# New step lists for the local attention layers and the stages behind them, and five idle products in the last attention of an eight-core transformer kernel

## The chip, the cores and the metric

The kernel runs on the 8 cores of one Trainium2 chip. Each core has five engines that run their own instruction lists: TensorE (PE, matrix products into PSUM; weight loads are shown apart as PEld), VectorE (DVE), ScalarE (ACT), GpSimd (POOL) and SyncE (SP, which here only issues DMA transfers). Engines wait for one another through semaphores. The time is device microseconds of the slowest core; no core waits for another, so every core's time is its own.

## The reference, cut to what matters

Four batches of 512 tokens of width 128, fp32. Two cores share a batch: both compute everything up to the last block on all 512 tokens, and in the last block each computes 256 queries.

```python
x = x + L0_xattn(norm(x), ctx)      # 16 heads, 77 context tokens
x = x + L0_ffn(norm(x))             # experts choose tokens
x = x + L1_xattn(norm(x), ctx)
x = x + L1_ffn(norm(x))             # six layers: local attention + gated feed forward
x = x + L2_xattn(ctx, ctx, norm(x)) # cross attention, one head
x = x + L2_ffn(norm(x))             # mixture of 8 experts, top 2, GELU
x = x + L3_xattn(norm(x), ctx)
x = x + L3_ffn(norm(x))             # conv, 16-head attention, experts with ReLU

# one layer of L1_ffn
q, k, v = split(shift_tokens(x) @ Wqkv)       # 16 heads of 64
q, k = rotate(l2norm(q) * qs), rotate(l2norm(k) * ks)
x = softmax(q @ k.T * 8, window 32 back) @ v @ Wo + x
a, gate = split(layernorm(shift_tokens(x)) @ W1 + b1)
x = a * gelu(gate) @ W2 + b2 + x
```

## The kernel before, in words

**Units and steps.** The six local layers are cut into two streams (halves of the tokens) and two groups of 8 heads: 24 units u, in which u//2 is layer and stream and u%2 the group. The work of a unit is cut into steps, and each engine takes its steps in a list written out by hand. `ORDER` holds one period of the list, that is two units, as unit offset, letter, number: in `2P9` it is step P9 of the unit 2 above the period's first. `steps` plays it 13 times, shifted by two units each; steps of units that do not exist are dropped. `END` holds what follows, with the unit written out: the last units' attention, and then the two cross attentions (`x` and `y`), the gates of the experts (`g`), their broadcast (`h`) and the expert products (`m`, on VectorE `w`) for the two halves 0 and 1 of the tokens. Since a semaphore orders the parts, a list can be permuted without changing what is computed.

**What the letters are.** On TensorE: P0 to P3 project q and k (L1008), P4 and P5 the values, P6 to P9 transpose the rotated q and k (L1017); S scores of two heads (L953, L960); T transposes of the probabilities (L970); C probabilities times values (L987); F0 output projection (L1028), F1 to F3 layer norm (L117, L122, L129), F4 to F6 first feed-forward product (L1044, L1045), F7 second (L1049). On ScalarE: P0 to P3 squares (L1102), P4 and P5 copies of the values (L1106), P6 to P9 copies of the transposes (L1116), R a square root (L1095), X the exponential (L1059), T copies of transposed probabilities (L1064), D copies of C (L1069), F1 and F3 layer norm (L135, L136, L1082), F4 to F6 the GELU (L1086). A change between exponential, root and GELU costs a table load. On VectorE: P rotation and sum of squares (L1180, L1183, with the reciprocal L1188 after P3), S maximum and subtraction (L1138, L1142), E sum and reciprocal (L1145, L1147), F0 and F7 residual additions (L1197, L1214, L1216), F2, F3 layer norm (L140, L150), F4 to F6 the gate (L1209), and N, four table builds (L1162) that do work only where the next unit begins a layer. On GpSimd: P additions (L1251), K scaling of q and k by the root (L1258), X scaling of the probabilities (L1238), F2 a power (L145).

**Waits that matter here.** P2 and P3 on TensorE wait until VectorE has rotated P0 and P1 (two PSUM banks). T waits for GpSimd's X and for ScalarE's copy of the T before (`p_nrm`, `p_pte`). C0 waits for the copies of T0 and T1, C1 for those of T2 and T3. P6 to P9 wait for GpSimd's K0 to K3, and P8 and P9 for the copies of P6 and P7. P0 waits for the copies of P9 of the unit before and, where the stream's input is new, for F7 on VectorE. S of n waits for VectorE's S of n-1. R on ScalarE waits for VectorE's P3.

**Behind the layers.** On VectorE `0v0` builds constants and waits for the context parameters and for ten small transfers, the last of which is `c_rank` (semaphore `moe_loaded`); SP issues them after the last projection. `0z0` adds a half of the layers' result to X, for which the first cross step `0x0` waits. `0x1` on ScalarE is the exponential of the cross attention, `0g1` that of the gate, `m` the GELU of the experts.

**Last attention.** `H_ORDER` is such a list for the last block: X computes scores of two heads (L1744, 32 rows of weights, two banks in turn), of which VectorE takes the maximum (M, L1864); T transposes the maxima (L1755), A subtracts them from the queries (L1857), K computes the scores again in transposed form (L1775), ScalarE takes the exponential (L1824), P sums with the values (L1791), V computes the values (L1731, L1732), S and R divide, W is the output product (L1802), O copies the core's own part of X. `keep_warm` (L161) issues products of two constants that nobody reads.

Of the kernel before, what the change touches and what calls it, by code (L numbers as in the profile page):

```python
# [25 lines left out]
P = 128  # L26
NCORES, BATCHES = 8, 4
T, S2 = 512, 77
# [32 lines left out]
def build(nc, a, out):  # L61

    with ExitStack() as ctx:
        def sb(name, shape, dt=F32):
            return ctx.enter_context(nc.sbuf_tensor(name, shape, dt))
# [6 lines left out]
        X = sb("X", [P, T])  # L72
# [84 lines left out]
        def keep_warm(pe, n, bank=0):  # L157


            for _ in range(n):  # L160
                pe.matmul(PS[:, bank, 0:P], CENTER, CENTER, start=True, stop=True)  # L161
# [627 lines left out]
        def l1x_pool(pool):  # L789
# [63 lines left out]


        ORDER = {
# [7 lines left out]
        }  # L863

        END = {
# [16 lines left out]
        }  # L882

        def steps(engine):
# [752 lines left out]
        def late_pool(pool, b, what, n):  # L1637
# [9 lines left out]
            else:  # L1647
# [30 lines left out]
        K_BANK, Q_BANK, V_BANK, PV_BANK3, TURN_BANK = 4, 5, 6, 7, 6  # L1678


        H_ORDER = {
# [3 lines left out]
        }  # L1685

        def h_steps(engine):
# [10 lines left out]
        def l3f_tensor(pe):  # L1698
# [8 lines left out]
            pe.wait_ge(h_own, 3)  # L1707
            pe.matmul(PS[:, Q_BANK, 0:TQ], WQKV3[:, 0, :], H_OWN, start=True, stop=True).then_inc(h_proj, 1)
            for what, n in h_steps("pe"):
                {"V": l3f_values, "X": l3f_max, "T": l3f_turn, "K": l3f_scores, "P": l3f_pv, "S": l3f_sums, "W": l3f_out}[what](pe, n)  # L1710
            keep_warm(pe, 2, bank=3)
            l3f_sums(pe, 1)
            keep_warm(pe, 11, bank=3)
# [14 lines left out]
        def l3f_values(pe, i):  # L1728
            for t in range(2 * i, 2 * i + 2):
                o = PS[:, V_BANK, t * P:(t + 1) * P]  # L1730
                pe.matmul(o, H_C1[:, t * P:(t + 1) * P], WQKV3[:, 2, :], start=True, stop=False)  # L1731
                mm = pe.matmul(o, ONEROW[:, :], BV3, start=False, stop=True)  # L1732
            mm.then_inc(h_proj, 1)

        def l3f_max(pe, n):
            m, t, s0 = max_pair(n)
# [465 lines left out]
```

## Time and profile before

| | us |
|---|---|
| median of 3 runs (lowest, highest) | 855.77 (855.51, 857.18) |
| the profiled execution | 855.69 |
| its span on the slowest core (7) | 853.9 |
| spans of the eight cores | 843.7 to 853.9 |
| busy of PE, DVE, ACT, POOL | 772.0, 575.9, 518.6, 376.2 |

The profile is of one execution on the slowest core. Busy shares tell little in this kernel, since its stages have different limits. Read for each stage what the waiting engine waits for, and which of these waits lies on the chain that ended last. TensorE's products overlap and their ends are modelled, so a start is worth more than an end.

### The profile page before, as it was taken

To read this page: it belongs to the slowest core of one execution; us is meant where nothing else is said; L and a number is where in the kernel's file an instruction comes from. 1 tells how busy PE (TensorE), PEld (TensorE's weight loads), DVE (VectorE), ACT (ScalarE), POOL (GpSimd) and SP (SyncE) were. 2 spreads that over 40 slices of the span, in tenths; PEclk is the share of its full clock that TensorE was granted. 3 is DMA by queue.
4 is the path that set the end of the run, shared out by engine and by line. 5 is a ranking of instruction groups with operands and counts; after the bars stand their busy time and mean duration, and the time that the engine had idled before them with its cause. 6 is when DMAs were issued, how large, how long until landed. Compare 5 with 4: busy or idle time off the path is not lost.

```text
span 853.9 us, 18473 instructions; the slowest of 8 cores (843.7 to 853.9 us)
## 1 busy us (share of the span) xinstructions
PE 772.0 (90%) x7174; PEld 524.6 (61%) x7174; DVE 575.9 (67%) x1173; ACT 518.6 (61%) x945; POOL 376.2 (44%) x472
## 2 busy tenths in 40 slices
PE   7799897799899999989898999899968999999998
PEld 5574394356565656556565666556656788765677
DVE  2839645688878887888788878878763534346432
ACT  1535313477777777777777877777753566534443
POOL 3416304675657574857575756666623000000000
PEclk9999989899999999999999999999989999997999
DMA  7500000132104111311221121111062000400000
GB/s 196 176 2 0 1 2 0 25 88 57 26 27 113 56 27 49 90 57 26 66 72 57 26 82 57 57 51 51 20 170 99 2 0 1 161 38 1 2 1 6
DMA packets 21553, 43.52 MB, mean 51 GB/s; under 512 B 7677, under 2 KB 10972, under 8 KB 20060
## 3 DMA queue, kind: packets, MB, share of 16 engines
q1 hardware_dynamic: 21468, 42.36, 17.0%
q8 instruction: 57, 0.93, 0.4%
q14 instruction: 28, 0.23, 0.1%
HBM read 31.21 MB, written 0.13 MB: 37 GB/s over the span
## 4 chain that ended last, share of the span: by engine, by line
PE 53%; DVE 22%; issue 9%; ACT 8%; POOL 6%; SPq 1%; DMA 1%; DVEq 0%; POOLq 0%; ACTq 0%
PE PS L1008 8%; DVE ARENA L1180 7%; PE PS L1496 5%; PE PS L1507 5%; PE PS L987 4%; PE PS L161 4%; POOL ARENA L1258 3%; PE PS L970 2%; DVE ARENA L1183 2%; PE PS L1044 2%; PE PS L1017 2%; PE PS L129 2%; PE PS L1744 2%; PE PS L1045 2%; POOL ARENA L1251 2%
## 5 line engine op out<-in xcount | busy, mean ns | idle before, releaser
L1251 POOL TENSOR_TENSOR ARENA<-ARENA 128x256 f32<-128x256 f32 x192 | 135.3, 728 | 86.3 <-DVE ARENA L1180 86.2
L1008 PE MATMUL PS<-WQKV,Y 128*128 128x512 f32 x288 | 151.9, 630 | 10.7 <-DVE ARENA L1180 6.1
L145 POOL TENSOR_TENSOR LN_R<-LN_S,NHALF 128x2 f32<-128x2 f32 (+1 forms) x32 | 22.1, 696 | 253.6 <-DVE LN_S L140 253.5
L1180 DVE TENSOR_TENSOR ARENA<-PS,ARENA 128x1024 f32<-128x1024 f32 x96 | 117.1, 1220 | 8.7 <-ACT ARENA L1102 8.2
L1238 POOL TENSOR_TENSOR ARENA<-ARENA 128x384 f32<-128x384 f32 x96 | 78.4, 827 | 61.7 <-DVE ARENA L1147 61.7
L1258 POOL TENSOR_TENSOR ARENA<-ARENA 128x512 f32<-128x512 f32 x96 | 98.4, 1051 | 2.0 <-ACT ARENA L1095 1.1
L1102 ACT ACTIVATE ARENA<-PS 128x512 f32<-128x512 f32 x96 | 57.3, 597 | 60.7 <-PE PS L1008 60.7
L1008 PEld LDWEIGHTS PS<-WQKV,Y 128*128 128x128 f32 x288 | 47.1, 190 | 49.4 <-issue 22.2
L1064 ACT ACTIVATE ARENA<-PS 128x512 f32<-128x512 f32 x96 | 57.6, 600 | 24.6 <-PE PS L970 24.6
L1017 PE MATMUL PS<-IDF,ARENA 128*128 128x128 f32 x384 | 58.6, 287 | 11.7 <-ACT ARENA L1116 8.2
L1527 ACT ACTIVATE ARENA<-PS,M_B 128x256 f32<-128x256 f32 x96 | 45.1, 474 | 33.6 <-PE PS L1496 33.4
L1145 DVE TENSOR_REDUCE ARENA<-ARENA 128x4 f32<-128x384 f32 x96 | 52.1, 543 | 19.5 <-ACT ARENA L1059 19.3
L1183 DVE TENSOR_REDUCE ARENA<-ARENA 128x8 f32<-128x512 f32 x96 | 64.9, 676 | 0.0
L1138 DVE TENSOR_REDUCE ARENA<-PS 128x4 f32<-128x384 f32 x96 | 51.9, 541 | 13.6 <-PE PS L960 12.2
L1142 DVE TENSOR_TENSOR ARENA<-PS,ARENA 128x384 f32<-128x384 f32 x96 | 53.6, 558 | 10.4 <-DVE ARENA L1138 0.9
L1017 PEld LDWEIGHTS PS<-IDF,ARENA 128*128 128x128 f32 x384 | 42.4, 143 | 23.3 <-POOL ARENA L1258 17.3
L970 PEld LDWEIGHTS PS<-IDF,ARENA 64*128 64x128 f32 x768 | 32.0, 139 | 40.2 <-issue 24.5
L1507 PE MATMUL PS<-ARENA,MOEW 128*128 128x256 f32 x192 | 55.6, 379 | 0.7 <-ACT ARENA L1527 0.4
L970 PE MATMUL PS<-IDF,ARENA 64*128 64x64 f32 x768 | 44.8, 236 | 11.1 <-ACT ARENA L1064 10.6
L987 PEld LDWEIGHTS PS<-ARENA,MOEW 128*64 128x64 f32 x1536 | 47.7, 138 | 10.5 <-ACT ARENA L1064 8.9
L1116 ACT ACTIVATE ARENA<-PS 128x512 f32<-128x512 f32 x96 | 51.9, 594 | 2.5 <-PE PS L1017 2.2
L987 PE MATMUL PS<-ARENA,MOEW 128*64 128x64 f32 x1536 | 52.7, 224 | 0.4 <-ACT ARENA L1069 0.4
(339 smaller groups left out, 1558.0 us busy)
## 6 DMA issues: line engine op xcount, KB each, us to landing
WQKV<-L1F_qkv SPq DMA_DIRECT2D x12, 768.0 KB, 5.2
MOEW<-MOEW SPq DMA_DIRECT2D x36, 256.0 KB, 3.3
MOEW<-L2F_w SPq DMA_DIRECT2D x4, 1024.0 KB, 8.0
MOEW<-L3F_w SPq DMA_DIRECT2D x4, 1024.0 KB, 7.5
WO<-L1F_wo SPq DMA_DIRECT2D x6, 512.0 KB
W<-L1F_w SPq DMA_DIRECT2D x6, 341.0 KB
MOEW<-MOEW SPq DMA_DIRECT2D x12, 128.0 KB, 3.2
MOEW<-L0F_g SPq DMA_DIRECT2D x1, 1024.0 KB, 8.5
```

The lines of the kernel that those rows point to most:

```text
L970: mm = pe.transpose(PS[:, PT_BANK + r, sub(c, QS)], L_P[n][half(r), c // NTS, c % NTS, :], IDF[half(r), half(r)])
L987: mm = pe.matmul(PS[half(v), PV_BANK + n, j * TS + t * P + r * QS:j * TS + t * P + (r + 1) * QS], values, L_PK[2 * n + j][:, r, v, t, :], ...
L1008: pe.matmul(PS[:, proj_bank(p), :], tokens(i % NS)[:, t * P:(t + 1) * P], W_QKV[:, g, q, :], start=True, stop=True).then_inc(p_proj, 1)
L1017: mm = pe.transpose(PS[:, proj_bank(j), h * P:(h + 1) * P], L_QK[j][:, h * P:(h + 1) * P], IDF[:, :])
L1064: act.activation(L_PK[n].rearrange("p r v t n -> p r (v t n)"), PS[:, PT_BANK:PT_BANK + 2, 0:2 * NTS * QS], ACT.Copy).then_inc(p_pte, 1)
L1102: act.activation(L_SQ[p % 2], PS[:, proj_bank(p), :], ACT.Square).then_inc(p_sq, 1)
L1180: dve.tensor_tensor(L_T12[p % 2].rearrange("p k (h d) -> p k h d", h=8), raw, both, ALU.mult).then_inc(p_t12, 1)
L1183: dve.tensor_reduce(L_SS[:, 8 * p:8 * p + 8], L_SQ[p % 2].rearrange("p (h d) -> p h d", h=8), AX, ALU.add).then_inc(p_ss, 1)
L1238: pool.tensor_tensor(seen(n), seen(n), by_query(L_RS[n]), ALU.mult).then_inc(p_nrm, 1)
L1251: ins = pool.tensor_tensor(qk[:, :, v, :], t1[:, :, v, :], t2[:, :, 1 - v, :], ALU.add)
L1258: pool.tensor_tensor(qk, qk, along(L_RN[:, 8 * p:8 * p + 8], DH), ALU.mult).then_inc(p_qk, 1)
L1507: pe.matmul(PS[:, ACC_BANKS[e % 2], 0:TS], M_W2[:, e, c, :], M_H[g % NH_RING], start=c == 0, stop=c == NC - 1).then_inc(m_down, 1)
```

## The change

The lists of all four engines are replaced, in `ORDER`, `END` and `H_ORDER`, and a helper for the idle products is added. `ORDER` now begins at another point of the same cycle. To compare, here is one period as it is played in the middle of the layers, written from P0 of unit 10 (the parts after `...` are the same on both sides):

```
PE   before 10P0 10P1 8T1 8T2 10P2 10P3 9S1 8T3 8C0 8C1 10P4 10P5 9S2 10P6 10P7 9S3 9T0 10P8 10P9 9T1 10S0 11P0 ...
PE   after  10P0 8T1 10P1 8T2 10P2 8C0 10P3 8T3 9S1 8C1 10P4 10P5 9S2 10P6 10P7 9S3 10P8 10P9 9T0 10S0 9T1 11P0 ...
PE   before (later) 10F6 10S3 11P8 11P9 10F7     after 10F6 11P8 10S3 11P9 10F7
ACT  before 10P0 10P1 8T1 8T2 10P2 10P3 8T3 9X0 10R 10P4 8D0 10P5 9X1 9X2 10P6 10P7 9T0 10P8 10P9 9X3 9T1 11P0 8D1 9T2 11P1 9T3 11P2 9D0 9D1 11P3 ...
ACT  after  10P0 8T1 10P1 8T2 9X0 10P2 10P3 8D0 8T3 10R 10P4 10P5 9X1 10P6 10P7 9X2 10P8 10P9 9T0 9X3 8D1 9T1 11P0 9T2 11P1 9T3 9D0 11P2 9D1 11P3 ...
DVE  before 9S1 9E0 9S2 9E1 9E2 9S3 9E3 10S0 11P0 to 11P3 10F0 10S1 10F2 12N 10F3 10S2 10F4 10E0 10E1 10F5 ...
DVE  after  9S1 9E0 9S2 9E1 9S3 9E2 10S0 9E3 11P0 to 11P3 10F0 12N 10F2 10S1 10F3 10E0 10S2 10F4 10E1 10F5 ...
POOL before 10K0 10K1 9X0 10K2 10K3 9X1     after 10K0 10K1 10K2 10K3 9X0 9X1
```

The last units and what follows, first part of each list (`u` two-digit units of the layers, one digit the later stages):

```
PE   before 22F7 22T0 23S0 22T1 22T2 23S1 22T3 22C0 22C1 23S2 23S3 23T0 0x0 23T1 0x1 23C0 0x2 23T2 0x3 23T3 0x4 23C1 0x5 0x6 0x7 0g0 24F0 0g1 0g2 24F1 0g3 24F2 0m0 0m1 24F3 0m2 24F4
PE   after  22F7 22T0 23S0 22T1 22T2 23S1 22C0 23S2 22T3 23T0 23S3 22C1 0x0 0x1 23T1 0x2 0x3 23T2 0x4 23C0 0x5 23T3 0x6 0x7 23C1 0g0 0g1 24F0 0g2 0m0 0m1 24F1 0m2 24F2 0m3 0g3 24F3 0m4 0m5 24F4
ACT  before 0g0 24F1 0g1 0m0 24F3 0m1 0m2 0m3 0m4 24F4     after 0g0 0m0 0m1 24F1 0m2 0m3 0g1 24F3 0m4 0m5 24F4
DVE  before 22F5 0v0 22F6 22S3 22E2 22E3 23S0 22F7 23S1 0z0 23E0 23S2 23E1 23S3 23E2 23E3 0x0 0x1
DVE  after  22F5 22F6 22S3 22E2 22F7 22E3 23S0 23S1 23E0 23S2 0v0 0z0 23E1 23S3 0x0 23E2 0x1 23E3 0x2
```

Further back, the places of `0h`, `1x`, `1g`, `0y`, `1y` among the expert products move by a few steps; on GpSimd `0v0` goes from behind `0x0` to ahead of `1y0`. The last attention and the helper:

```diff
         H_ORDER = {
-            "pe": "V0 X0 X1 V1 X2 X3 X4 T0 X5 X6 K0 X7 K1 X8 ... K14 K15 W0 P12 P13 P14 P15",
-            "dve": "M0 M1 M2 M3 M4 A0 M5 M6 M7 M8 M9 A1 M10 M11 M12 A2 M13 M14 E0 M15 O1 A3 R0",
+            "pe": "V0 X0 X1 Z0 V1 X2 X3 Z1 X4 Z2 T0 Z3 X5 X6 K0 Z4 X7 K1 X8 ... K14 K15 P12 P13 W0 P14 P15",
+            "dve": "M0 M1 M2 M3 M4 A0 M5 M6 M7 M8 M9 A1 O1 M10 M11 M12 A2 M13 M14 E0 M15 A3 R0",
         }
...
+        def l3f_warm(pe, n):
+            keep_warm(pe, 1, bank=PV_BANK3)
```

## Rows read from the trace of the kernel before

**Rows 1.** The cores: span and mean granted clock of TensorE.
```profile
core 3: 851.0 us, clock 0.978
...
core 7: 853.9 us, clock 0.972
```

**Rows 2.** Windows by stage: busy us of each engine, clock, DMA.
```profile
617.00:654.00 37.00, 26.77 (x381) 19.92 (x381) 20.04 (x52) 19.00 (x37) 14.71 (x20) 0.91 0.40 116
761.00:806.00 45.00, 45.00 (x362) 26.29 (x362) 25.24 (x27) 22.37 (x44) 0.00 (x0) 0.85 0.01 1
```

**Rows 3.** Chain of waits, local layers: start, us, what.
```profile
422.92 1.22 DVE ARENA L1180
...
452.10 1.53 DVE ARENA L1162 x2
```

**Rows 4.** Waits of TensorE, 200 to 600 us: total us, times, longest.
```profile
PE PS L970 <- ACT ARENA L1064: 8.7, 10, 0.9
PE PS L1017 <- ACT ARENA L1116: 6.7, 9, 0.7
```

**Rows 5.** L1162, table builds: duration ns min/median/max, first and last start.
```profile
L1162 DVE TENSOR_TENSOR ARENA<-ROPE,QKS x24: 417/420/1267, 135.3 to 534.9; 128x256 f32<-128x256 f32 x24
```

**Rows 6.** Timeline of VectorE: F3 of an even and of an odd period.
```profile
451.33 2.28 DVE L1162 TENSOR_TENSOR ARENA<-ROPE,QKS 128x256 f32<-128x256 f32 x4
453.65 0.42 DVE L150 TENSOR_TENSOR ARENA<-LN_C,PS 128x256 f32<-128x256 f32 x1
...
494.61 0.42 DVE L150 TENSOR_TENSOR ARENA<-LN_C,PS 128x256 f32<-128x256 f32 x1 [1.58 <-PE PS L129]
```

**Rows 7.** TensorE's timeline in one period: start, us, line, [idle before <-releaser].
```profile
421.05 1.96 PE L1008 MATMUL PS<-WQKV,Y 128*128 128x512 f32 x4 [0.49 <-issue]
...
424.27 0.46 PE L970 MATMUL PS<-IDF,ARENA 64*128 64x64 f32 x8 [0.87 <-ACT ARENA L1064]
...
427.89 2.09 PE L987 MATMUL PS<-ARENA,MOEW 128*64 128x64 f32 x64
...
452.37 0.71 PE L129 MATMUL PS<-IDF,LN_R 128*128 128x128 f32 x4 [0.19 <-POOL LN_R L145]
...
462.33 1.95 PE L1008 MATMUL PS<-WQKV,Y 128*128 128x512 f32 x4 [0.18 <-issue]
```

**Rows 8.** Timeline of ScalarE in the same first half.
```profile
428.01 0.60 ACT L1064 ACTIVATE ARENA<-PS 128x512 f32<-128x512 f32 x1 [0.34 <-PE PS L970]
...
432.66 1.28 ACT L1059 ACT_TABLE_LOAD   x1
```

**Rows 9.** Timeline of VectorE at the transition.
```profile
624.38 0.32 DVE L1629 TENSOR_SCALAR ARENA<-WQKV 128x308 f32<-128x308 f32 x1 [0.79 <-DMA WQKV<-vctx]
628.08 0.48 DVE L1209 SCALAR_TENSOR_TENSOR ARENA<-PS,B,ARENA 85x256 f32<-85x256 f32 x1 [3.38 <-DMA RANK<-c_rank]
```

**Rows 10.** Timeline of TensorE at the transition.
```profile
628.62 2.93 PE L1049 MATMUL PS<-ARENA,W 128*128 128x256 f32 x6 [4.40 <-DVE ARENA L1209]
...
653.62 0.88 PE L117 MATMUL PS<-X,LN_W 128*128 128x256 f32 x2 [0.58 <-DVE X L1439]
654.30 5.16 PE L1028 MATMUL PS<-ARENA,WO 128*128 128x256 f32 x16
```

**Rows 11.** Window over the transition, columns as in rows 2.
```profile
626.00:634.00 8.00, 5.08 (x42) 3.56 (x42) 3.50 (x9) 1.39 (x3) 1.61 (x2) 0.57 0.58 155
```

**Rows 12.** Table loads ahead of the experts' GELU: busy us, mean ns, idle before.
```profile
L1527 ACT ACT_TABLE_LOAD x4 | 5.1, 1283 | 0.1
```

**Rows 13.** Line L1744, first scores of the last attention, cores 7, 3, 5.
```profile
L1744 PE MATMUL PS<-ARENA x64: 586/692/1218, 762.4 to 792.0; 32*128 32x512 f32 x64
...
L1744 PE MATMUL PS<-ARENA x64: 586/589/1217, 763.3 to 789.1; 32*128 32x512 f32 x64
...
L1744 PE MATMUL PS<-ARENA x64: 586/588/692, 763.3 to 788.2; 32*128 32x512 f32 x64
```

**Rows 14.** Line L161, the idle products.
```profile
L161 PE MATMUL PS<-LN_W x316: 272/275/561, 5.8 to 851.1; 128*128 128x128 f32 x158
```

More of the change, by code:

```diff
@@ L1709, in l3f_tensor @@
             for what, n in h_steps("pe"):
-                {"V": l3f_values, "X": l3f_max, "T": l3f_turn, "K": l3f_scores, "P": l3f_pv, "S": l3f_sums, "W": l3f_out}[what](pe, n)
+                {"V": l3f_values, "X": l3f_max, "T": l3f_turn, "K": l3f_scores, "P": l3f_pv, "S": l3f_sums, "W": l3f_out, "Z": l3f_warm}[what](pe, n)
             keep_warm(pe, 2, bank=3)
```

49 rows, old and new, of tables (END, H_ORDER, ORDER) are left out of this document.

## The prediction

> **What bounds the kernel now.** I read the cores first: the slowest, core 7, sets the time, 2.9 us behind core 3 [rows 1]. Then the stages by windows: the whole kernel is mostly TensorE work, but between 617 and 654 us TensorE is busy 26.77 of 37 us, and the last attention (761 to 806 us) runs at a granted clock of 0.85 [rows 2]. In the local layers one period takes 41.28 us (421.05 to 462.33, [rows 7]), and the chain of waits goes round all engines: VectorE's rotations (L1180), GpSimd's scaling (L1258), then TensorE (L1008), the tables (L1162) [rows 3]. The reader is to see that no engine bounds a period alone: TensorE waits, but only where the chain passes. Its list of waits names the two that return in every period, transposes L970 behind ScalarE's copy (8.7 us in 10) and L1017 behind L1116 (6.7 us in 9) [rows 4].
>
> **The change, part by part.** No instruction of the layers is added or removed, no DMA either; lists are permuted, and five 128x128 products come in. The sum is made against the profiled execution, 855.69 us (span 853.9), 0.1 us under the median 855.77.
>
> *Table builds, second half of each even period.* Before, N (four operations) follows F2 and stands ahead of F3 on VectorE. It took 2.28 us from 451.33, where three of the four last 0.42 and one up to 1.27 us [rows 5, 6], beside GpSimd's power (L145); F3 began only at 453.65 [rows 6], though its product of 0.71 us had started at 452.37 [rows 7], and the builds are on the chain [rows 3]. In the odd period, without builds, F3 waits for TensorE itself [rows 6]. After, N stands between F0 and F2, where VectorE waits for TensorE, and S1 behind F2. F3, ScalarE's F3, F4 come 0.5 us earlier. What follows to the next P0 is a chain without slack, so 0.5 us stays. Five such periods (24 operations, four of them in the first layer ahead of it all): -2.5 us. Bounds: 0 (S1, moved late, becomes what F3 or TensorE's S2 waits for) and -0.55.
>
> *First half of each period.* Before: P0 P1 T1 T2 P2 P3 S1 T3 C0 C1 P4. T2 waited 0.87 us for T1's copy [rows 7]. After, P1 lies between T1 and T2: that wait goes. But P2 then waits for VectorE's first rotation, 422.92 + 1.22 [rows 3], and starts at 424.2; C0 (half of 2.09 us, [rows 7]) now runs ahead of P3, which so ends at about 427.45, and C1 waits for T3's copy. On ScalarE that copy now stands behind P3's square and D0: 427.5, 428.0, 428.45 to 429.05 at its spacing of 0.48 us, against 428.01 before [rows 8]. C1 starts at 429.2 instead of 428.9 (the second half of the two C that began at 427.89, [rows 7]), P4 and P5 about 0.3 later. D0 no longer stands between the two V copies, which gives half of a ScalarE step back; so P5's copy, the table load behind it (432.66) and X1 come 0.2 us later. P8 waits for P6's copy as before (the L1116 of [rows 4]) but P6's copy stands ahead of X2 now, so P8 starts 0.2 us earlier; then come P9, T0, S0 and last T1, which waits for T0's copy, ScalarE's next after P9. By this the second P0 of the period starts 0.18 us later than before. GpSimd's new order (K2, K3 ahead of X0) is a swap of equal work. So I take +0.18 us for 11 halves: +2.0 us. Bounds: +1.2 us each (a second wait like P8's 0.74, [rows 4], on top of the 0.18 and of the 0.3 at C1) and -0.87 each (the whole wait of T2 is won); I take the worked value since each of its terms has a row, with nothing left over.
>
> *The second half otherwise*: VectorE's E0, E1 and S3 on TensorE move into gaps; the chain F6, table load, X2, E2, F7 is the same. Nothing; if S3, now behind P8, came late, E2 would carry it, 0.1 us.
>
> *Transition to the cross attention.* Before, VectorE runs the block 0v0 ahead of 22F6. It waits there for c_rank, and 22F6 starts at 628.08 after 3.38 us [rows 9]; TensorE's F7 after 4.40 us idle, and it takes 2.93 us [rows 10] because the granted clock has fallen: 0.57 over 626 to 634 [rows 11], that is, mostly the lower of its two levels. After, 0v0 stands behind 23S2, some 8 us on, when c_rank is long there. Won: 4.4 us, 1.5 us on F7 (2.93 against half of it) and about 0.9 us on the products up to 633.5 that ran at half rate. Lost: 0v0's own work, four short steps that ended with one of 0.32 at 624.38 [rows 9], about 1.3 us, now lies ahead of X+=Y (0z0) and so of the first cross step; and 23C1 (half of such a 2.09 as in [rows 7]), moved ahead of 0g0, costs 0.5 us, the rest fitting the wait for x5. Together -5.0 us at 0g0, which stood at 653.62 [rows 10]. SP is not moved past anything: the parameters and experts are issued as before, and the second half of the experts, which waits for 23C1, comes earlier.
>
> *MoE front.* 0g1 now goes ahead of 24F0, which before held it back for 5.16 us [rows 10]: the first expert products come sooner, but the stage is paced by TensorE's total, so this wins only its idle time, about 1.5 us. Against it ScalarE's exponential 0g1 now stands among the expert Gelus: two more table loads, 1283 ns each with 0.1 us idle in all four [rows 12], 2.6 us, half of it hidden behind F3 to F5. I take 0 for the pair, bounds -3 and +2.6. Here the Trainium skill (ScalarE: Activation LUTs, "What ACT_TABLE_LOAD costs") speaks against the change: it puts 1380 ns of drain on top of each load, 2.66 us a switch. By it the pair would cost 5.3 us of ScalarE and the sum would stand 2.7 us higher. The trace shows no such drain.
>
> *Last attention.* Between the first scores (L1744) and the last of them core 7 takes 29.5 us, core 3 25.8 and core 5, none of whose products exceeds 0.692 us, 24.9 [rows 13]. The extra products (275 ns at full level, [rows 14]) keep TensorE occupied while it waits for VectorE's maxima. On cores 7 and 3 single ones last 1.2 us, the lower level. If the full level holds on all cores, core 7 wins 4.6 and core 3 0.9. Of the 1.4 us that five products take, most lie in waits; those behind T0 and K0 stand ahead of scores that VectorE takes without a pause, so 0.4 us is lost. Slowest is then core 3, 851.0 - 0.9 + 0.4 = 850.5: -3.4 us. Bounds: 0 to 1.4 for the products, 0 to 4.6 for the clock. A rule that speaks against this part: the Trainium skill (TensorE: Matmul & The Clock Gate, "Part 3: Packing small matmuls") lets a weight load overlap running products only where the row groups differ. The scores use 32 rows, the idle products all; by that each would close the overlap and cost its weight load as well. O1 earlier and W0 later on this list stand in pauses: nothing.
>
> Sum: 855.69 - 2.5 + 2.0 - 5.0 + 0 - 3.4 = **846.8 us**.
>
> **The rivals.**
> A: the clock falls in the last attention in spite of the idle products. For it: before, TensorE's row there is full as well (45.00 of 45 us, [rows 2]), and two of the three cores shown fell. Against: core 5 ran the same list without a fall. The 3.4 us go and the products cost 0.7: about 851. Chance 0.22. By the rule on row groups it would be this case and some 1 us more.
> B, the slower side: in the first half C1 waits for T3's copy behind D0, P4 and P5 and the table load slip, and S0 and T1 behind T0 add their own wait. Place: PE between P3 and P4. Price: +1.2 us in each of 11 periods, 13.2 us in place of 2.0, which makes 858. It decides from about 1.0 us a period, where it eats the other 10.9 us. Against: VectorE's rotations cover part of it. Chance 0.06.
> C: the transition's gain is given back in the MoE front: table loads between the Gelus stall the experts, and g0 meets the wait for the squares. +4 us: 851. Chance 0.15.
> D: the periods lose T2's wait outright, -0.87 for 11: 846.8 - 2.0 - 9.6 = 835. For it: the wait is there each time [rows 4], and VectorE has idle time in every period. Against: VectorE's rotations (L1180) start no sooner. Chance 0.13.
> E: that the lists change nothing at all: the chain takes the same turns; 0.02 for within 0.2%.
> The forecast has the other 0.42.
>
> **How the numbers follow.** 846.8 is the likeliest case. Its own bounds (local layers -3 to +3, transition -8 to -3.5) and A and C give 841 to 852.5; B and D, 0.19, are left out. A measurement of this kernel tells 0.2%, 1.7 us. Faster: all but B, E and a corner of C: 0.90; within: 0.04; slower: 0.06.
>
> **What would show it.** Right: F3 in even periods directly behind its products; no wait at T2 but one at C1 of 0.7 us and at P2; the period 41.1 to 41.4 us; no idle stretch above 1.5 us on TensorE between 617 and 640 and the full level kept there; 0g0 about 5 us sooner counted from 23P5; the first to last L1744 within 24.5 to 26 us on all cores. Wrong: a period below 40.5 or above 42 us (D, B), cores at the lower level after 760 us (A), expert products waiting for ScalarE (C).

## The result

The changed kernel takes 0.9866 of the time of the kernel before, 95% interval [0.9836, 0.9896]: about 844.4 us against a median of 855.85 us. The ratio rests on two executions, 845.28 us (the profiled one) and 842.65 us. In some executions, whatever the kernel, a group of cores shows a lower clock and spans over 20 us longer (two of the changed kernel's four, and the profiled ones of e6 and e8 below); these executions or, in the profiles, these cores are left out.

The cores of the changed kernel first: two lines of that view, the slowest core and the quickest.

```profile
core 5: 843.5 us, clock 0.982
...
core 7: 834.1 us, clock 0.988
```

The span of a core says little by itself: on core 5 the local layers begin at 141.7 us, on core 7 at 132.1, and this difference of a start that varies from execution to execution is the difference of the spans. So from here on I compare stretches between the starts of products on TensorE, the same ones in every kernel, as a mean over the cores (lowest and highest in brackets). "Ten periods" is the first product of unit 2 to that of unit 22; the next four columns count from the second of the two products of 23P5. "L1744" is the first score product of the last attention, X0, whatever its line in the kernel at hand.

| | ten periods | 22F7 | 0g0 | first expert product | first L1744 | first to last L1744 |
|---|---|---|---|---|---|---|
| before | 412.65 | 12.0 (11.2-13.7) | 38.2 (36.1-41.1) | 47.6 (46.3-49.9) | 146.7 (145.2-148.8) | 26.34 (24.88-29.51) |
| after | 411.57 | 7.4 (all) | 31.9 (30.6-33.3) | 38.5 (37.0-40.2) | 137.7 (136.2-139.4) | 25.32 (25.32-25.33) |

From the first product of unit 2 to the end that makes 678.1 us before and 667.4 us after, 10.8 us less: 1.1 in the ten periods, 6.2 up to 0g0, 2.8 from there to the last attention, 1.0 in its scores, and 0.3 back (0.18 ahead of 23P5, and 0.14 behind the scores, where the list ends with W0 behind two more P; no run shows W0 alone).

**The local layers.** TensorE's timeline in the changed kernel, same period as [rows 7], lines one lower than before:

```profile
421.34 1.10 PE L1007 MATMUL PS<-WQKV,Y 128*128 128x512 f32 x2 [0.49 <-issue]
...
424.47 1.12 PE L1007 MATMUL PS<-WQKV,Y 128*128 128x512 f32 x2 [0.20 <-DVE ARENA L1179]
...
429.40 1.15 PE L986 MATMUL PS<-ARENA,MOEW 128*64 128x64 f32 x32 [0.73 <-ACT ARENA L1063]
...
462.22 1.10 PE L1007 MATMUL PS<-WQKV,Y 128*128 128x512 f32 x2 [0.18 <-issue]
```

The wait of T2 is gone. In its place P2 waits for VectorE's rotation and C1 for ScalarE's copy. The copy stands on ScalarE behind P3's square and D0, all three without a pause, as against [rows 8]:

```profile
427.77 0.60 ACT L1101 ACTIVATE ARENA<-PS 128x512 f32<-128x512 f32 x1 [1.54 <-PE PS L1007]
428.27 0.59 ACT L1068 ACTIVATE ARENA<-PS 128x512 f32<-128x512 f32 x1
428.75 0.60 ACT L1063 ACTIVATE ARENA<-PS 128x512 f32<-128x512 f32 x1
```

TensorE's list of waits over 200 to 600 us [rows 4] accordingly has another line at its head:

```profile
PE PS L986 <- ACT ARENA L1063: 7.4, 10, 0.7
PE PS L1016 <- ACT ARENA L1115: 5.4, 9, 0.6
```

VectorE in the second half, against [rows 5, 6]: the four builds now run ahead of F2, none of the 24 takes over 426 ns any more, and F3 waits only for its own product.

```profile
449.93 1.43 DVE L1161 TENSOR_TENSOR ARENA<-ROPE,QKS 128x256 f32<-128x256 f32 x4
...
453.53 0.42 DVE L150 TENSOR_TENSOR ARENA<-LN_C,PS 128x256 f32<-128x256 f32 x1 [0.45 <-PE PS L129]
```

```profile
L1161 DVE TENSOR_TENSOR ARENA<-ROPE,QKS x24: 416/418/426, 135.8 to 533.3; 128x256 f32<-128x256 f32 x24
```

F3 comes 32.19 us behind the period's first product, where it came 32.60 behind it before. What the long build ran beside shows on GpSimd, in the kernel before:

```profile
451.49 0.82 POOL L145 TENSOR_TENSOR LN_R<-LN_S,NHALF 128x2 f32<-128x2 f32 x1 [3.19 <-DVE LN_S L140]
452.29 1.04 POOL L1258 TENSOR_TENSOR ARENA<-ARENA 128x512 f32<-128x512 f32 x1
```

The four builds fill 451.33 to 453.61. The first three, of some 0.42 us each, lie beside the power L145 and are not longer for it. The fourth starts at 452.35, 0.06 us behind the first scaling product L1258, and takes 1.26 us; on this core the same pair stands at each of the five long builds. So it is the scaling of q and k that made it long, and not the power. The Trainium skill (SBUF — State Buffer, "SBUF: two separate sides") says that of an operation of VectorE with two SBUF inputs and one of GpSimd that reads SBUF, the one that starts first has the shared ports for its whole instruction and the other is blocked. The trace agrees for L1258 (1.26 us beside it, 0.42 away from it), and shows no such blocking of the builds beside the short L145.

**The transition.** 22F7 and then the windows over it, on core 5, which kept a fall of the clock, and core 3, which had none (columns as in [rows 2]; rows 10 and 11 are those of before). Core 3 is 2.5 us ahead, so its windows are too: the first window of either core holds the same steps.

```profile
624.10 1.46 PE L1048 MATMUL PS<-ARENA,W 128*128 128x256 f32 x6
...
646.93 1.22 PE L1379 MATMUL PS<-ARENA,WQKV 128*128 128x256 f32 x2 [0.47 <-ACT ARENA L1403]
```

```profile
core 5: us, PE busy (x) PEld busy (x) DVE busy (x) ACT busy (x) POOL busy (x), PEclk, DMA share, GB/s
617.00:640.00 23.00, 18.74 (x289) 14.24 (x288) 17.17 (x46) 15.74 (x30) 10.76 (x13) 1.00 0.51 159
640.00:650.00 10.00, 9.21 (x93) 6.68 (x91) 2.56 (x8) 2.56 (x6) 0.83 (x1) 0.54 0.01 2
...
core 3: us, PE busy (x) PEld busy (x) DVE busy (x) ACT busy (x) POOL busy (x), PEclk, DMA share, GB/s
614.50:637.50 23.00, 18.75 (x289) 14.25 (x288) 17.26 (x45) 15.74 (x30) 10.65 (x13) 1.00 0.59 159
637.50:647.50 10.00, 7.84 (x102) 5.81 (x102) 2.63 (x9) 5.10 (x10) 1.52 (x2) 1.00 0.17 42
```

22F7 follows at once and takes 1.46 us instead of 2.93. But the clock has not stayed up on all cores: on core 5 it is mostly at the lower level from 640 to 650 us, in the cross steps (the product of the second fence line takes 1.22 us). Ahead of that both cores had the same steps and the same 18.7 us of work in 23 us, all of it at full level. The reader is to see that one list, equally busy, fell on one core and not on the other. Between 22F7 and 0g0 five of the eight cores fell, three did not.

**The expert front.** ScalarE, the two table loads that 0g1 adds among the experts:

```profile
660.69 1.28 ACT L1514 ACT_TABLE_LOAD   x1
661.99 0.22 ACT L1514 ACTIVATE ARENA<-ARENA 128x16 f32<-128x16 f32 x1
...
663.04 1.28 ACT L1526 ACT_TABLE_LOAD   x1
664.34 0.84 ACT L1526 ACTIVATE ARENA<-PS,M_B 128x256 f32<-128x256 f32 x2
```

The next operation starts 0.02 us behind each load. The drain of 1380 ns that the Trainium skill (ScalarE: Activation LUTs, "What ACT_TABLE_LOAD costs") adds to a load is not there; the measurement decides. TensorE, whose first expert product starts at 656.89 us, shows no wait up to 668.

**The last attention.** Line L1746 is the L1744 of [rows 13]. Core 5, 3 and 7 of the changed kernel:

```profile
L1746 PE MATMUL PS<-ARENA x64: 586/588/692, 756.1 to 781.4; 32*128 32x512 f32 x64
...
L1746 PE MATMUL PS<-ARENA x64: 586/588/692, 750.3 to 775.6; 32*128 32x512 f32 x64
...
L1746 PE MATMUL PS<-ARENA x64: 586/588/692, 746.8 to 772.1; 32*128 32x512 f32 x64
```

No product at the lower level on any core, and 0.44 us more than the core of before that had none either (24.88).

### The profile page after: what moved, and what is told of

Its sections match the earlier page's. It is cut to its first block, busy times and chain, and to the rows that moved or that the text cites. A ratio compares the mean times of both kernels' runs of the same rounds, so it can differ in the third digit from the quotient of the medians.

```text
span 843.5 us, 18500 instructions; the slowest of 8 cores (834.1 to 843.5 us)
## 1 busy us (share of the span) xinstructions
PE 768.2 (91%) x7184; PEld 522.9 (62%) x7184; DVE 572.6 (68%) x1173; ACT 519.4 (62%) x947; POOL 375.0 (44%) x472
## 4 chain that ended last, share of the span: by engine, by line
PE 58%; DVE 17%; ACT 11%; issue 10%; POOL 3%; DMA 0%; ACTq 0%; DVEq 0%; SPq 0%; POOLq 0%
PE PS L1007 11%; PE PS L986 6%; PE PS L1495 5%; PE PS L1506 5%; PE PS L161 4%; DVE ARENA L1179 4%; ACT L1058 3%; PE PS L129 2%; PE PS L1043 2%; PE PS L1016 2%; PE PS L1044 2%; POOL ARENA L1250 2%; PE PS L969 2%; ACT ARENA L1115 2%; DVE ARENA L1144 2%
## 5 line engine op out<-in xcount | busy, mean ns | idle before, releaser
L1007 PE MATMUL PS<-WQKV,Y 128*128 128x512 f32 x288 | 154.9, 634 | 11.6 <-DVE ARENA L1179 7.5
L145 POOL TENSOR_TENSOR LN_R<-LN_S,NHALF 128x2 f32<-128x2 f32 (+1 forms) x32 | 21.5, 677 | 249.1 <-DVE LN_S L140 249.1
L1179 DVE TENSOR_TENSOR ARENA<-PS,ARENA 128x1024 f32<-128x1024 f32 x96 | 117.2, 1221 | 11.2 <-ACT ARENA L1101 11.1
L986 PEld LDWEIGHTS PS<-ARENA,MOEW 128*64 128x64 f32 x1536 | 50.2, 141 | 28.6 <-ACT ARENA L1063 27.5
L1063 ACT ACTIVATE ARENA<-PS 128x512 f32<-128x512 f32 x96 | 57.3, 597 | 13.7 <-PE PS L969 13.7
L986 PE MATMUL PS<-ARENA,MOEW 128*64 128x64 f32 x1536 | 56.9, 229 | 8.1 <-ACT ARENA L1063 8.1
L969 PEld LDWEIGHTS PS<-IDF,ARENA 64*128 64x128 f32 x768 | 31.8, 138 | 44.5 <-issue 41.9
L959 PE MATMUL PS<-ARENA 64*64 64x96 f32 x1536 | 49.8, 247 | 1.7 <-ACT ARENA L1115 0.8
```

The source lines that it names most:

```text
L986: mm = pe.matmul(PS[half(v), PV_BANK + n, j * TS + t * P + r * QS:j * TS + t * P + (r + 1) * QS], values, L_PK[2 * n + j][:, r, v, t, :], ...
L1007: pe.matmul(PS[:, proj_bank(p), :], tokens(i % NS)[:, t * P:(t + 1) * P], W_QKV[:, g, q, :], start=True, stop=True).then_inc(p_proj, 1)
L1063: act.activation(L_PK[n].rearrange("p r v t n -> p r (v t n)"), PS[:, PT_BANK:PT_BANK + 2, 0:2 * NTS * QS], ACT.Copy).then_inc(p_pte, 1)
L1179: dve.tensor_tensor(L_T12[p % 2].rearrange("p k (h d) -> p k h d", h=8), raw, both, ALU.mult).then_inc(p_t12, 1)
```

## The experiments

Each ratio is to the kernel before, run on the same chip beside it. The code cuts show only the stretch of a list that changes; the rest of its line is left out. In the expectations, the numbers given for 0g0 are those of the last cross product 0x7, ahead of it with 23C1 between, and "the 31st product of the second half" is 1m31, the last one; the tables here have the true 0g0.

### The parts alone, and the idle products taken out

e1, the changed kernel without its idle products:

```diff
-"pe": "V0 X0 X1 Z0 V1 X2 X3 Z1 X4 Z2 T0 Z3 X5 X6 K0 Z4 X7 K1
+"pe": "V0 X0 X1 V1 X2 X3 X4 T0 X5 X6 K0 X7 K1
```

> The changed kernel without its five idle products (all else as changed). Theory (the products hold TensorE's full level through the last attention): without them some cores show 128x512 products of 1.2 us again and need 25.8 to 29.5 us from the first to the last L1744 product; the kernel ends 0.5 to 4 us later than the changed one, 0.988 to 0.991 of the kernel before. Rival (the level held because TensorE comes to this stage differently, the products only cost): every core takes 24.9 us there, 0.4 us less than the changed kernel's 25.3, and the whole ends 0.4 us sooner, 0.986.

Measured: 0.9891 [0.986, 0.9923], which overlaps the changed kernel's interval. First to last product of the line 24.87 to 28.52 us, mean 26.22. Its cores 0 and 4:

```profile
L1746 PE MATMUL PS<-ARENA x64: 586/587/692, 756.4 to 781.3; 32*128 32x512 f32 x64
...
L1746 PE MATMUL PS<-ARENA x64: 586/692/1217, 750.2 to 778.8; 32*128 32x512 f32 x64
```

e2, the kernel before with the five idle products (`keep_warm` with one product, into bank 7) and nothing else:

```diff
-"pe": "V0 X0 X1 V1 X2 X3 X4 T0 X5 X6 K0 X7 K1
+"pe": "V0 X0 X1 Z0 V1 X2 X3 Z1 X4 Z2 T0 Z3 X5 X6 K0 Z4 X7 K1
```

> The kernel before with only the five idle products put in. Theory: first to last L1744 product takes 25.3 us on all cores instead of 24.9 to 29.5, nothing else moves, and the slowest core wins 2 to 4 us: 0.996 of the kernel before, about 852.5 us. Rival (the fall of the level has its cause ahead of this stage, in the waits behind the layers): single cores still show 1.2 us products and the stage takes over 25.8 us on them; then the time is 0.999 to 1.002.

Measured: 0.9983 [0.9957, 1.001], and 25.32 to 25.33 us on all eight cores. The two agree: the products hold the level. The ratio is smaller than I expected and by itself can't be told from no change. Over all kernels of this study, all 74 cores with the products took 25.32 or 25.33 us, and of 32 without them only four were at 24.9, the rest at 25.8 to 32.7. The worth of the part is the mean without them, 26.2 to 26.7 us in three kernels (before, e1, e4) and 27.6 in e3, against 25.3: about 1 us, up to 2.3, and not the 4.2 us of one bad core.

e3, the kernel before with 0v0 moved on VectorE:

```diff
-22E1 22F5 0v0 22F6 22S3 22E2 22E3 23S0 22F7 23S1 0z0 23E0 23S2 23E1
+22E1 22F5 22F6 22S3 22E2 22E3 23S0 22F7 23S1 23E0 23S2 0v0 0z0 23E1
```

> The kernel before with only VectorE's block 0v0 (and 0z0 behind it) moved from ahead of 22F6 to behind 23S2. Theory: 22F7's first product comes 3.8 to 6.3 us sooner counted from 23P5 (7.4 us instead of 11.2 to 13.6), no granted clock below full level there, and the kernel before gets 4 to 6 us shorter: 0.994. It bears most of the change's 11 us. Rival (the time is given back in the first expert block, whose pace is set elsewhere): F7 sooner by the same, but from there to the 31st product of the second half 3 us or more longer, and 0.998 or more.

Measured: 1.0014 [0.9987, 1.0041]. 22F7 came at 7.4 us on all cores, as expected; 0g0 at 36.4 (34.1 to 38.7), 1.7 us sooner than before; the first L1744 at 146.9, not sooner at all. Windows of its core 5: 23P5 to 22F7, from there to 0x0, and the cross steps.

```profile
614.70:622.10 7.40, 7.16 (x75) 5.08 (x74) 5.51 (x13) 6.06 (x10) 6.24 (x7) 1.00 0.51 129
622.10:636.00 13.90, 10.61 (x195) 8.76 (x194) 9.58 (x27) 7.12 (x14) 2.72 (x4) 0.83 0.57 193
636.00:651.00 15.00, 13.74 (x115) 10.21 (x113) 4.52 (x15) 5.69 (x14) 6.16 (x10) 0.58 0.13 39
```

The fall did not go away with the wait: it moved down into the cross steps. From the first product of 0x0 to 0g0 the cores of the kernel before were never at the lower level and took 12.6 us; in e3 they took 16.4 us on the mean. The rival named this outcome and put the loss in the experts: some 1.9 us of it lie there, 3.8 in the cross steps. My theory of the transition fell with this run.

e4, the kernel before with VectorE's builds ahead of F2:

```diff
-1P3 0F0 0S1 0F2 2N 0F3
+1P3 0F0 2N 0F2 0S1 0F3
```

> The kernel before with only VectorE's order F0 S1 F2 N F3 made F0 N F2 S1 F3 in the even periods. Theory (the builds stood between F2's product and F3): the even period goes from 41.29 to 40.8 us, the odd one stays at 41.27; 5 times 0.5 = 2.5 to 3 us less, 0.997. Rival (S1, now behind F2, is late for TensorE, or the chain takes another way round): the even period stays within 0.1 us of 41.29 and the ratio is 0.999 to 1.001.

Measured: 0.997 [0.9948, 0.9992]; ten periods 409.70 us on the mean of the cores, 2.95 less, so 0.59 for each of the five with builds. Its builds:

```profile
L1162 DVE TENSOR_TENSOR ARENA<-ROPE,QKS x24: 414/418/427, 133.7 to 533.5; 128x256 f32<-128x256 f32 x24
```

Against the 411.57 of the changed kernel this also gives the price of its first half, 1.87 us in ten.

### The changed kernel with single parts undone

e5, the first halves as before (TensorE shown; ScalarE, VectorE, GpSimd likewise):

```diff
-0T0 1S0 2P0 0T1 2P1 0T2 2P2 0C0 2P3 0T3 1S1 0C1 2P4 2P5 1S2 2P6 2P7 1S3 2P8 2P9 1T0 2S0 1T1
+0T0 1S0 2P0 2P1 0T1 0T2 2P2 2P3 1S1 0T3 0C0 0C1 2P4 2P5 1S2 2P6 2P7 1S3 1T0 2P8 2P9 1T1 2S0
```

> The changed kernel with the first half of each period (T0 to the second P0) as before on all four engines, all else as changed. Theory (the new first half costs 0.18 us in each of some 11): ten periods from 2P0 to 22P0 take 409.7 us as in the run with the table order alone, not 411.6; TensorE waits 0.87 us at T2 again and still the second P0 comes 0.18 us sooner; the kernel is 1.9 us shorter than the changed one, 0.984 of the kernel before. Rival (the 0.18 us belongs to the joint of new first and new second half, the old half brings its wait with it): ten periods 411.5 us or more, 0.987 or above.

e6, 0v0 back ahead of 22F6:

```diff
                 for step in ORDER[engine].split():
+                    if engine == "dve" and i == UNITS // 2 - 2 and step == "2F6":
+                        yield 0, "v", 0
...
-"dve": "0v0 0z0 23E1
+"dve": "0z0 23E1
```

> The changed kernel with only VectorE's block 0v0 put back ahead of 22F6. Theory after the run with this step alone (which won nothing: 146.9 us from 23P5 to the first L1744 product, 146.7 before, 137.7 in the changed kernel): the granted clock is the price, and both the wait and the order of the cross steps let it fall, so here F7 comes at 11 to 13.6 us after 23P5 instead of 7.4, the level is low in the layers' last steps, and 23P5 to the first L1744 takes 142 to 145 us; 0.993 of the kernel before. Rival (0v0 is worth nothing in any order, its wait would be met elsewhere): 137.7 to 139 us, 0.987.

e7, TensorE's and ScalarE's steps from 22T0 to 0g0 as before:

```diff
-22T0 23S0 22T1 22T2 23S1 22C0 23S2 22T3 23T0 23S3 22C1 0x0 0x1 23T1 0x2 0x3 23T2 0x4 23C0 0x5 23T3 0x6 0x7 23C1
+22T0 23S0 22T1 22T2 23S1 22T3 22C0 22C1 23S2 23S3 23T0 0x0 23T1 0x1 23C0 0x2 23T2 0x3 23T3 0x4 23C1 0x5 0x6 0x7
```

> The changed kernel with TensorE's and ScalarE's steps from 22T0 to 0g0 as before, and VectorE's and all behind 0g0 as changed. Theory: the order of the cross steps among T and C is what keeps the level between F7 and 0g0; with the old one it falls there on all cores as in the run with 0v0 alone, F7 to 0g0 takes 27 to 30 us instead of 22 to 24.4, and 23P5 to the first L1744 142 to 146 us; 0.995 of the kernel before. Rival (VectorE's order, with 0x0 ahead of 23E2, and the expert lists carry it): within 1 us of 137.7 us, 0.987 to 0.988.

e8, all steps behind 0g0 as before (TensorE's first ones shown):

```diff
-0g0 0g1 24F0 0g2 0m0 0m1 24F1 0m2 24F2 0m3 0g3 24F3
+0g0 24F0 0g1 0g2 24F1 0g3 24F2 0m0 0m1 24F3 0m2 24F4
```

> The changed kernel with every step behind 0g0 as before on TensorE, ScalarE and VectorE. Theory (my zero for this part was wrong by the idle time ahead of the first expert product): 0g0 to the first expert product 9.4 to 11.1 us instead of 7.8 to 9.4, and only part of it is made up by the 31st product of the second half, so that 23P5 to the first L1744 takes 139.5 to 140.5 us; 0.989 of the kernel before. Rival (zero as predicted: TensorE's total paces the stage): 137.2 to 138.2 us, 0.9866.

Measured, with columns as above (e6 from four cores, e8 from six; of e8 one execution alone counts, 848.0 us, so it has no ratio):

| | ratio | ten periods | 22F7 | 0g0 | first expert product | first L1744 |
|---|---|---|---|---|---|---|
| after | 0.9866 [0.9836, 0.9896] | 411.57 | 7.4 | 31.9 | 38.5 | 137.7 |
| e3 | 1.0014 [0.9987, 1.0041] | 412.59 | 7.4 | 36.4 | 47.0 | 146.9 |
| e5 | 0.986 [0.9817, 0.9903] | 409.75 | 7.4 | 35.0 | 41.8 | 141.0 |
| e6 | 0.997 [0.9947, 0.9994] | 411.55 | 12.0 | 40.5 | 47.8 | 147.0 |
| e7 | 0.9941 [0.9909, 0.9973] | 411.53 | 7.4 | 36.4 | 45.6 | 145.2 |
| e8 | - | 411.54 | 7.4 | 33.2 | 42.8 | 142.7 |

e6 lost more than I expected: with 0v0 back the whole gain of 9.0 us is gone (147.0 from its four cores, 143.0 to 149.8; its ratio says the same from six executions). 22F7 there is again what [rows 10] show, on core 3:

```profile
626.04 2.93 PE L1050 MATMUL PS<-ARENA,W 128*128 128x256 f32 x6 [4.26 <-DVE ARENA L1210]
```

e7 lost 7.6 us of the same 9. So neither 0v0 nor the order of the cross steps is worth its share alone; each of the two, left out, gives nearly everything back. Worked out from the granted clock, the lower level holds between 22F7 and 0g0 for 5.2 us on the mean of the changed kernel's cores, 8.9 before, 14.1 in e7, 15.1 in e3 and 17.3 in e6. The window from 22F7 to 0g0 of e7's core 7:

```profile
621.50:651.10 29.60, 24.73 (x307) 19.23 (x306) 14.31 (x40) 12.83 (x28) 5.63 (x7) 0.66 0.35 103
```

e8 gave back 5.1 us: 1.3 at 0g0, which its edit doesn't touch (more cores had fallen by then), and 3.8 behind it, of which 3.0 ahead of the first expert product. Only in part is this the lists' own work. Core 1 of e8 kept the full level from 0g0 to 1m31, core 3 of the changed kernel likewise, so the two windows from 0g0 to 1m31 compare the lists alone:

```profile
645.20:726.40 81.20, 78.17 (x388) 64.76 (x385) 33.95 (x117) 47.09 (x96) 6.67 (x11) 1.00 0.14 53
```

```profile
644.70:724.60 79.90, 77.50 (x389) 64.89 (x386) 33.91 (x117) 49.27 (x98) 6.72 (x11) 1.00 0.14 54
```

At full level the new front wins some 1.3 us: 2.5 ahead of the first expert product, of which 1.1 to 1.2 are given back up to 1m31, where 24F1 and 24F2 have moved behind that product. The other 2.5 of the 3.8 us are the clock. From 0g0 to the first L1744 the lower level holds for 8.5 us on the mean in e8 and 5.9 in the kernel before, and for 0.3 in the changed kernel.

e5 won what was expected in the layers, 1.8 us, and lost 3.3 us behind 23P5 with the same steps there: all eight cores stood at the lower level in the cross steps, where in the changed kernel three had none of it. Core 3 of e5, 22F7 to 0x7:

```profile
621.90:647.50 25.60, 21.24 (x275) 16.04 (x274) 14.18 (x40) 11.89 (x27) 5.63 (x7) 0.73 0.32 105
```

### A swap on ScalarE, and idle products in the cross steps

e9, nine idle products more, each with a wait that its bank has been read (long true there):

```diff
-22C1 0x0 0x1 23T1 0x2 0x3 23T2 0x4 23C0 0x5 23T3 0x6 0x7 23C1 0g0 0g1 24F0 0g2 0m0
+22C1 0x0 0i0 0x1 23T1 0i0 0i0 0x2 0i0 0x3 23T2 0x4 23C0 0i1 0i1 0x5 23T3 0x6 0i1 0x7 23C1 0g0 0i2 0g1 24F0 0g2 0i2 0i2 0m0
...
+        def idle(pe, n):
+            pe.wait_ge(p_cx, 45 + n)
+            pe.matmul(PS[:, (6, 7, 6)[n], 0:P], CENTER, CENTER, start=True, stop=True)
```

> The changed kernel with nine more idle 128x128 products, put into TensorE's gaps between 0x0 and 0m0 (gaps of 0.5 to 0.95 us there). Theory: in this stretch the level falls because TensorE waits so often; occupied, it keeps the full level on all cores, and 23P5 to the first L1744 product takes 136.2 to 136.8 us on each (136.2 on cores that don't fall, up to 140 on those that do in the changed kernel). The slowest core wins 1 to 3 us: 0.984 of the kernel before. Rival (the products cost more than the gaps hold, or the fall has its cause ahead of them): cores without a fall take 137 us or more, or some cores still fall; 0.987 or above.

e10, these nine in e5:

```diff
-0T0 1S0 2P0 0T1 2P1 0T2 2P2 0C0 2P3 0T3 1S1 0C1 2P4 2P5
+0T0 1S0 2P0 2P1 0T1 0T2 2P2 2P3 1S1 0T3 0C0 0C1 2P4 2P5
...
-22C1 0x0 0x1 23T1 0x2 0x3 23T2 0x4 23C0 0x5 23T3 0x6 0x7 23C1 0g0 0g1 24F0 0g2 0m0
+22C1 0x0 0i0 0x1 23T1 0i0 0i0 0x2 0i0 0x3 23T2 0x4 23C0 0i1 0i1 0x5 23T3 0x6 0i1 0x7 23C1 0g0 0i2 0g1 24F0 0g2 0i2 0i2 0m0
```

> Both: the first half of each period as before, and the nine idle products between 0x0 and 0m0. Theory: the two gains add, because the 3.3 us that the old first half lost behind 23P5 (141.0 against 137.7 us) was the level alone: ten periods 409.7 us and 23P5 to the first L1744 136.2 to 136.8 us on all cores, together 4 to 5 us less than the changed kernel: 0.981 of the kernel before, faster than both. Rival (the old half leaves the joint with the cross steps later in some other way): 23P5 to the first L1744 138 us or more at full level, 0.984 or above.

e11, the changed kernel with one swap on ScalarE:

```diff
-2P2 2P3 0D0 0T3 2R 2P4
+2P2 2P3 0T3 0D0 2R 2P4
```

> The changed kernel with only ScalarE's copy T3 of the even units put ahead of D0. Theory (the prediction's first half: C1 waits 0.7 us for that copy, and P4, P5 and all behind come later for it): C1's wait falls to 0.3 us, the second P0 comes 0.3 to 0.4 us sooner in the even units' halves, five or six times, and ten periods take 409.5 to 410 us instead of 411.6. Rival (the second P0 is set by the rotations and the copies of P, not by C1): C1's wait falls and the time goes into P8's or P4's wait, ten periods 411.3 to 411.6 us.

e12, the swap, the nine products, and four more ahead of 22T2 and 23T0, where TensorE waits 0.78 us each:

```diff
-22T0 23S0 22T1 22T2 23S1 22C0 23S2 22T3 23T0
+22T0 23S0 22T1 0i3 0i3 22T2 23S1 22C0 23S2 22T3 0i3 0i3 23T0
```

> The changed kernel with ScalarE's copy T3 ahead of D0, the nine idle products between 0x0 and 0m0, and four more ahead of 22T2 and 23T0. Theory (what the copy won in the layers, -4.9 us, is in part lost behind 23P5, 140.0 against 137.7 us, by the granted clock alone: F7 to 0x0 took 12.05 us or more on seven cores and 0x0 to 0g0 11.95 to 13.3): occupied, 0x0 comes 11.2 us behind F7, 0g0 10.65 us behind 0x0, the first expert product 7.8 us behind 0g0 on all cores; ten periods stay at 406.65 us; 23P5 to the first L1744 takes 136.2 to 137.5 us, and the slowest core wins 2 to 3 us over the run with the copy alone: 0.976 of the kernel before, the fastest of all. Rival (the fall only moves on: it takes the expert stage instead, as on five cores of the run with the nine products, 74.1 to 75.1 us instead of 73.7): 23P5 to the first L1744 still 138.5 us or more, 0.978 or above, no different from the run with the copy alone.

| | ratio | ten periods | 0g0 | first expert product | first L1744 | unit 2 to the end |
|---|---|---|---|---|---|---|
| after | 0.9866 [0.9836, 0.9896] | 411.57 | 31.9 (30.6-33.3) | 38.5 | 137.7 (136.2-139.4) | 667.4 |
| e9 | 0.9827 [0.9788, 0.9866] | 411.55 | 30.9 (30.6-32.7) | 37.2 | 137.4 (136.2-139.7) | 667.1 |
| e10 | 0.982 [0.9783, 0.9857] | 409.84 | 31.5 (30.6-31.8) | 37.9 | 137.8 (136.2-139.0) | 665.6 |
| e11 | 0.9791 [0.9756, 0.9825] | 406.65 | 33.7 (33.0-35.5) | 40.4 | 140.0 (138.6-142.7) | 664.3 |
| e12 | 0.9774 [0.975, 0.9798] | 406.67 | 30.6 (30.6-30.9) | 37.0 | 136.9 (136.2-137.5) | 661.2 |

e11 is the clearest result of the study. C1's wait of 0.73 us fell to 0.24, and P4 comes 8.66 us into the period instead of 9.14:

```profile
423.27 0.50 PE L959 MATMUL PS<-ARENA 64*64 64x96 f32 x16
424.01 1.15 PE L986 MATMUL PS<-ARENA,MOEW 128*64 128x64 f32 x32 [0.24 <-ACT ARENA L1063]
425.10 1.98 PE L1007 MATMUL PS<-WQKV,Y 128*128 128x512 f32 x4
```

All of it stays: ten periods are 4.9 us shorter, 0.49 each. I had expected 0.3 to 0.4 us in five or six of them, but the first half with this pair stands in every period. 2.3 us of it are lost again behind 23P5.

e9 and e10 met the theory up to the experts and missed it behind. From the first product of 0x0 to the first expert product all cores now ran at full level, 19.0 us; but from there to 1m31 six of eight cores of e9 took 74.1 to 75.1 us instead of 73.7 (which all cores of the changed kernel took), so the fall moved once more, and its first L1744 came 0.2 us sooner on the mean, not 1.2. The gain of their ratios over 0.9866 is within the intervals. In e12 no core falls from 22F7 to 1m31 (0g0 within 0.35 us on all cores), only behind it five of eight lose 1.0 us each, and it is the fastest kernel here: a median of 837.5 us where before had 856.5 on that chip, with an interval clear of the changed kernel's. Windows from 22F7 to the first expert product, core 5 of e11 and core 5 of e12:

```profile
616.70:648.70 32.00, 26.59 (x334) 20.59 (x333) 15.37 (x44) 14.75 (x31) 6.32 (x8) 0.84 0.43 144
```

```profile
614.00:643.60 29.60, 26.89 (x362) 21.27 (x361) 15.35 (x44) 14.79 (x31) 6.32 (x8) 1.00 0.47 158
```

The thirteen products add 0.3 us of busy time and take away 2.4 us, since all others run at full level. They cost nothing themselves: core 3 of the changed kernel, which did not fall, takes the same 29.6 us for this stretch without them. That e12 is faster than e11 rests on these stretches (661.2 against 664.3 us); the two ratios overlap.

## Why the prediction was right, and where it was not

The time, 846.8 us against some 844.4, and its side were right; of its terms two were right in mechanism and size, two were right in sign or bound only, and one had the wrong mechanism. That the sum came so near is in part luck: the last attention was taken 2.4 us too large and the expert front 2.8 too small, and the two cancel.

- **Table builds**: -0.5 for each of five; 0.59 measured alone (e4). That the builds held F3 back was right. The slight excess lies outside the upper bound of 0.55 that I gave. The reading "beside GpSimd's power (L145)" was wrong: the 1.27 us build ran beside the first scaling product L1258, at 452.29, which follows the power. Moving the builds ahead of F2 takes them away from both, so the term came out all the same.
- **First halves**: +0.18 each, worked out wait by wait, and measured at 0.18 to 0.19 (e4 and e5 against after; the second P0 stands 17.00 us into the period of [rows 7], 421.34 to 438.34, instead of 16.82). Periods were to last 41.1 to 41.4 us: they last 40.88 with builds and 41.46 without, so only the mean, 41.16, lies in that range. C1 waits 0.73 us where 0.7 was forecast, P2 waits for the rotation. Rival D had the wait of T2 won outright: it was not, but the step that stopped it was D0 ahead of the copy on ScalarE, and e11 shows that one swap wins 0.49 a period. The prediction named this step and took it as given.
- **Transition**: -5.0 at 0g0, measured -6.2 on the mean and -5.0 against core 7. The size was near, but the step "Won: 4.4 us, 1.5 us on F7 and about 0.9 us on the products up to 633.5" took the gain as 0v0's. e3 made exactly this step and kept 1.7 us at 0g0 and none at the last attention. The fall of the clock is no fixed property of the stretch behind one wait; with the wait gone it came in the next stretch with pauses. What keeps the level up longer is the new order of the cross steps together with 0v0 (e6, e7), and it does so on three cores of eight fully. "The full level kept there", from 617 to 640 us, was one of the prediction's signs of being right; it came true on four cores and failed on the others (a granted clock of 0.88 on core 0).
- **Expert front**: 0, bounds -3 and +2.6; measured -2.8 from 0g0 to the last attention, and +3.8 when undone (e8). "The stage is paced by TensorE's total, so this wins only its idle time, about 1.5 us" was near for the lists' own work, 1.3 us at full level. Two steps failed. The 1.3 us set against it for the table loads did not come, as TensorE shows no wait among them. And the clock was left out: the old front fell in every core's stage behind 0g0, the new one hardly, which is worth the rest. By the drain that the Trainium skill (ScalarE: Activation LUTs, "What ACT_TABLE_LOAD costs") puts on each load, the part would have been worse by an estimated 2.8 us (two times 1.38).
- **Last attention**: -3.4; the products do hold the level everywhere, which refutes rival A, and cost 0.44 us where 0.4 was forecast. The step that was mis-sized is the choice of the slowest core of one execution as the measure of the fall: the mean over cores is 1.0 us. The Trainium skill (TensorE: Matmul & The Clock Gate, "Part 3: Packing small matmuls") lets a weight load overlap running products only where the row groups differ. The "some 1 us more" that the prediction drew from this did not come, 0.44 us being what was forecast without it; since most of the five lie in waits, the runs do not tell whether their loads overlapped.
- **Rivals B and C**: B did not happen; its place, C1, was right, its price was not. C did not happen in the changed kernel, but it is what e3 did.

Open is what decides on a given core whether the level falls in a stretch with pauses. The same steps behind 23P5 fell on all cores of e5 and on five of eight in the changed kernel; the periods ahead of them differ by 0.18 us. The runs show that filling the pauses prevents it in the stretch that is filled, not what sets it off; in e9 and e12 it came later instead, on six and on five cores.

## What to carry to other kernels

Where short waits let TensorE's clock fall, count the cost of the whole stretch up to the next stage that is full, not of the wait: removing one wait may only move the fall, and a few idle products in the pauses that stay can be worth more than the waits themselves. Compare stages from mark to mark on all cores, since spans carry the cores' different starts and a single slow core misleads on the size of a random effect. And a wait that a worked-out schedule shows in every period is a question to the list in front of it: one swap on ScalarE won 4.9 us in the layers, where the whole change won 1.1.

## What was unexpected of the hardware

The granted clock fell on core 5 of the changed kernel behind 23 us with 18.7 us of work, whose pauses were 0.8 us and shorter from 22F7 on, and its mean was 0.54 over 10 us in which TensorE was busy for 9.2. Thirteen idle products in such pauses cost no time that shows: with them core 5 of e12 needs 29.6 us from 22F7 to the first expert product, core 5 of e11 32.0, and a core of the changed kernel that did not fall 29.6 without them. A build of 0.42 us on VectorE takes 1.26 us when it starts just behind a scaling product of GpSimd, and 0.42 beside GpSimd's short power.
